# A gated cross-attention kernel: paired maxima on a new plan, exponentials over two banks, earlier first keys

**Profile.** The page is one execution under the profiler, slowest core; times in us unless marked ns, Lnnn a source line. Parts: engine busy times, 40 slices in busy tenths (PEclk is TensorE's granted clock), DMA queues, the critical chain, the costliest instruction groups (busy, mean ns, idle before and its releaser), DMA issues.

```text
span 403.5 us, 13809 instructions; the slowest of 8 cores (400.0 to 403.5 us)
## 1 busy us (share of the span) xinstructions
PE 379.8 (94%) x5970; PEld 287.4 (71%) x5970; DVE 298.1 (74%) x572; ACT 253.7 (63%) x477; POOL 165.7 (41%) x162
## 2 busy tenths in 40 slices
PE   6879899999989999889999999999999999999996
PEld 5458554555444586557888898888988867788886
DVE  5769786899926577987878878788787868767443
ACT  3653588678598545866767767677676658334442
POOL 2340130049970400339765764656546696000000
PEclk9989999999999999999999999999999999999999
DMA  8966133222000100410223013130131140000000
GB/s 195 191 117 144 56 106 107 80 93 69 4 2 3 42 2 20 127 43 2 106 44 96 21 35 106 42 103 12 38 108 42 47 165 3 2 0 2 2 2 26
DMA packets 14701, 24.25 MB, mean 60 GB/s; under 512 B 1275, under 2 KB 9852, under 8 KB 14628
## 3 DMA queue, kind: packets, MB, share of 16 engines
q1 hardware_dynamic: 14225, 23.09, 20.8%
q10 hardware_dynamic: 416, 0.28, 0.3%
HBM read 17.37 MB, written 0.26 MB: 44 GB/s over the span
## 4 chain that ended last, share of the span: by engine, by line
PE 73%; DVE 13%; ACT 5%; issue 4%; DMA 3%; POOL 0%; SPq 0%; ACTq 0%; DVEq 0%; POOLq 0%
PE bank L1184 57%; PE bank L1403 13%; DVE MX L898 8%; ACT PB L658 3%; DMA U<-W1H 2%; DMA U<-ctx_t 2%; PE bank L1190 1%; PE bank L1431 1%; DVE U L984 1%; DVE WQ L984 1%; ACT ACC L551 1%; PE bank L1568 0%; DVE CTL L840 0%; DVE R L879 0%; ACT R L592 0%
## 5 line engine op out<-in xcount | busy, mean ns | idle before, releaser
L898 DVE TENSOR_REDUCE MX<-bank 128x1 f32<-128x400 f32 (+1 forms) x256 | 133.5, 569 | 45.1 <-PE bank L1184 44.2
L658 ACT ACTIVATE PB<-bank 128x512 f32<-128x512 f32 (+1 forms) x208 | 120.8, 595 | 40.6 <-PE bank L1184 38.1
L530 POOL TENSOR_TENSOR ACC<-ACC,PB 128x512 f32<-128x512 f32 (+1 forms) x77 | 106.5, 1383 | 59.5 <-DVE ACC L969 32.0
L1184 PE MATMUL bank<-U 109*32 109x512 f16 (+2 forms) x920 | 71.9, 359 | 7.9 <-ACT PB L658 2.7
L1184 PEld LDWEIGHTS bank<-U 109*32 109x32 f16 x920 | 26.5, 96 | 36.4 <-ACT PB L658 16.2
L1403 PE MATMUL bank<-PB,U 128*32 128x256 f32 (+2 forms) x520 | 49.3, 380 | 0.2 <-ACT PB L658 0.2
L1403 PE MATMUL bank<-PB,R 128*64 128x256 f32 (+1 forms) x312 | 41.7, 380 | 0.0
L1184 PE MATMUL bank<-QA,R 128*64 128x256 f16 x312 | 39.7, 273 | 0.8 <-ACT PB L658 0.5
L1184 PE MATMUL bank<-QB,R 128*64 128x256 f16 x312 | 39.7, 272 | 0.0
L1184 PE MATMUL bank<-W1H,CTH 128*64 128x128 f16 (+2 forms) x338 | 37.2, 219 | 0.0
L1184 PE MATMUL bank<-W1L,CTH 128*64 128x128 f16 (+2 forms) x338 | 37.1, 219 | 0.0
(11 more groups left out here) (195 smaller groups left out, 762.9 us busy)
## 6 DMA issues: line engine op xcount, KB each, us to landing
S<-w SPq DMA_DIRECT2D x14, 512.0 KB, 4.7
R<-R SPq DMA_DIRECT2D x12, 200.1 KB, 3.1
U<-W1H SPq DMA_DIRECT2D x6, 200.1 KB, 4.8
U<-ctx_t SPq DMA_DIRECT2D x3, 400.0 KB, 8.3
R<-wk SPq DMA_DIRECT2D x2, 512.0 KB, 3.9
R<-wv SPq DMA_DIRECT2D x2, 512.0 KB, 3.2
WQ<-wq SPq DMA_DIRECT2D x2, 512.0 KB, 3.4
WO<-wo SPq DMA_DIRECT2D x2, 512.0 KB, 4.2
```

The source lines that it names most:

```text
L530: nc.gpsimd.tensor_tensor(out=ACC[0:kr, n % 2, :], in0=ACC[0:kr, n % 2, :], in1=PB[0:kr, s % PR, :], op=ALU.add).then_inc(p_added, 1)
L658: nc.scalar.activation(PB[0:kr, s % PR, :], SBANK[s % 2][0:kr, :], ACT.Exp, scale=L.scale).then_inc(exp_done[l], 1)
L898: nc.vector.tensor_reduce(MX[:, i, qt, ch:ch + 1], MBANK[l][c % len(MBANK[l])][:, 0:w], axis=AX.X, op=ALU.max).then_inc(mx_reduced[l], 1)
L1184: last = mm(o[at:to], lhs[:, at:to], rhs, **flags)
```

**Old kernel.**

| | before |
|---|---|
| time, median of 3 (us) | 404.12 (403.73 to 405.05) |
| profiled execution: time, span of its slowest core (us) | 405.29, 403.5 |
| PE busy | 379.8 us, 94% |
| VectorE (DVE) busy | 298.1 us, 74% |
| ScalarE (ACT) busy | 253.7 us, 63% |
| GpSimd (POOL) busy | 165.7 us, 41% |
| share of the chain that ended last: PE, DVE, ACT | 73%, 13%, 5% |
| of it the maxima (DVE MX) and the exponentials (ACT PB) | 8%, 3% |

**Computes.**

```python
# x: (1, 2048, 256), ctx_1024: (1, 1601, 256), 16 heads in both attentions
x = x + tanh(g_xattn[0]) * L0_xattn(layernorm(x), ctx_1024)   # head size 16, a bias by distance, bq, bkv, bo
x = x + tanh(g_ffn[0])   * L0_ffn(layernorm(x))               # quantised 256x256 weights (FP6 blocks of 32)
x = x + tanh(g_xattn[1]) * L1_xattn(layernorm(x), ctx_1024)   # head size 64
x = x + tanh(g_ffn[1])   * L1_ffn(layernorm(x))               # 8 experts, the 2 best of each token

# both attentions
scores = einsum('bhqd,bhkd->bhqk', q, k) * scale              # L0: + bias
attn = softmax(scores, axis=-1)
out = einsum('bhqk,bhkd->bhqd', attn, v)
```

**Patch.**

- The first attention's maxima are reduced two banks at a time: 16 reductions an iteration instead of 32, each over 2 x 401 keys (neighbouring chunks share one key). The eight banks become one tensor so that a pair can be addressed as one operand.
- Its plan is a list over all three iterations, and maxima of a later iteration may be done in an earlier one; nearly all units have one pair or none.
- In the last iteration two units are scored into two neighbouring banks and one exponential covers both, with two such pairs in turn; the value products come two units later than before.
- The first keys of the second attention move from units 13 to 22 to units 3 to 15, into other banks.
- GpSimd makes the high halves of W1, in quarters, instead of VectorE, and splits three of the four parts ahead of the last two query pairs.
- 24 warm-up matmuls instead of 13 stand at PE's start.

```diff
--- before.py
+++ after.py
...
 NCH = len(CHUNKS)
+WMAX = (C - 1) // NCH
...
 class Layer:
-    def __init__(self, n, heads, scale, chunks, turn_at, den_at, out_at):
+    def __init__(self, n, heads, scale, chunks, turn_at, den_at, out_at, group):
...
         self.slot = P // heads
-        self.chunks = heads * NT * NCH
+        self.group = group
+        self.chunks = heads * NT * NCH // group
...
         self.out_at = out_at
-        starts = [sum(chunks[:u]) for u in range(self.units + 1)]
-        self.plan = [range(a, b) for a, b in zip(starts, starts[1:])]
+        self.plan, done = {}, 0
+        for s, count in enumerate(chunks):
+            last = self.chunks * (self.iters - 1)
+            self.plan[divmod(s, self.units)] = [divmod(c, self.chunks) for c in range(done, min(done + count, last))]
+            done += count
+        assert done >= last
...
         return 2 if self.n == 1 and n == self.iters - 1 else 0
+    def paired(self, n):
+        return self.n == 0 and n == self.iters - 1
...
         start, odd = s - u, self.units % 2
-        if u > LAG:
+        if u > LAG and not self.paired(n):
             return range(s - LAG - 1, s - LAG + 1) if u % 2 else range(0)
+        if self.paired(n) and u > 1:
+            return range(s - LAG - 3, s - LAG - 1) if u % 2 and u > 3 else range(0)
...
 def program(nc, a, out):
-    L0 = Layer(0, 4, D0 ** -0.5 / KSCALE, [2, 2, 2, 2, 1, 0, 1, 0, 1, 2, 2, 2, 1, 2, 2, 2, 2, 2, 2, 2], 22, 4, 12)
-    L1 = Layer(1, 2, D1 ** -0.5, [2, 2, 1, 1, 1, 1, 1, 2, 2, 2, 1], 11, 3, 8)
+    maxima = [0, 2, 0, 1, 1, 1, 0, 1, 0, 1, 1, 1, 1, 1, 1, 0, 1, 1, 0, 1, 1, 0, 1, 1, 1, 1]
+    maxima += [1, 0, 1, 1, 0, 1, 0, 0, 1, 0, 1, 0, 0, 0, 0, 1, 1, 1, 1, 1, 1, 0, 1, 1, 1, 0]
+    maxima += [2, 0, 1, 1, 0, 1, 1, 0, 1, 0, 1, 0, 0, 1, 0, 1, 1, 0, 1, 1, 0, 0, 0, 0, 0, 0]
+    L0 = Layer(0, 4, D0 ** -0.5 / KSCALE, maxima, 22, 4, 12, 2)
+    L1 = Layer(1, 2, D1 ** -0.5, 7 * [2, 2, 1, 1, 1, 1, 1, 2, 2, 2, 1, 0, 0], 11, 3, 8, 1)
...
         GE = sb("GE", [P, NEXP, NT], F32)
-        BANK = [es.enter_context(nc.psum_tensor(f"bank{i}", [P, 512], F32)) for i in range(8)]
+        BANKS = es.enter_context(nc.psum_tensor("bank", [P, 8, 512], F32))
+        BANK = [BANKS[:, i, :] for i in (0, 1, 2, 4, 5, 6, 3, 7)]
...
         estage = [S[:, :]] * (NEXP - 1) + [U[:, 0:2 * WHALF]]
-        MBANK = ([BANK[0], BANK[1], BANK[2], BANK[6]], BANK[0:2])
+        MBANK = ([BANKS[:, 2 * i:2 * i + 2, :] for i in range(2)], BANK[0:2])
...
         SBANK = BANK[3:5]
+        SPAIR = (BANKS[:, 4:6, :], BANKS[:, 0:2, :])
...
             if l == 0 and n == 0:
-                half, pair, ch, i, qt = c // 16, c // 8 % 2, c // 4 % 2, c // 2 % 2, c % 2
-                ch, i = NCH // 2 * half + ch, 2 * pair + i
-            else:
-                i, qt, ch = c // (NT * NCH), c // NCH % NT, c % NCH
-            return i, qt, ch
+                part, pair, i, qt = c // 8, c // 4 % 2, c // 2 % 2, c % 2
+                return 2 * pair + i, qt, part
+            parts = NCH // LS[l].group
+            return c // (NT * parts), c // parts % NT, c % parts
...
         SPREAD = 6
-        K1_SLOTS = {13: 0, 16: 1, 19: 2, 22: 3}
-        WARM_START, WARM_NORM, WARM_HIGH = 13, 21, 3
+        K1_SLOTS = {3: 0, 7: 1, 11: 2, 15: 3}
+        WARM_START, WARM_NORM, WARM_HIGH = 24, 21, 3
...
         AHEAD = 3
-        FIRST_K = [[1, 2, 6, 1], [6, 3, 6, 3], [6, 3, 2, 6]]
+        FIRST_K = [[6, 2, 6, 2], [6, 3, 6, 3], [6, 3, 2, 6]]
...
             pool.wait_ge(q0_lo, 2)
-            for p in range(2, PAIRS):
+            def queries0_rest(p):
...
                 pool.wait_ge(q0_rest, 2 * (p - 2) + 2)
-            for v in range(2):
-                for k in range(KC):
-                    i = 2 * v + k
+            def split_w1(v, k):
+                pool.wait_ge(w1_loaded[v], 16 * KC)
+                if (v, k) == (0, 0):
+                    pool.wait_ge(stacked_first, 48)
+                    for n in range(L0.iters):
+                        pool.wait_ge(stacked[n], 48)
+                for b in range(4):
+                    i = 4 * (2 * v + k) + b
+                    at = slice(256 * b, 256 * b + 256)
+                    nc.gpsimd.tensor_scalar(W1H[:, v, k, at], W1S[:, v, k, at], WSCALE, 0.0, ALU.mult, ALU.add).then_inc(w1_high, 1)
                     pool.wait_ge(w1_high, i + 1)
-                    for b in range(4):
-                        at = slice(256 * b, 256 * b + 256)
-                        nc.gpsimd.tensor_scalar(W1S[:, v, k, at], W1S[:, v, k, at], WSCALE, 0.0, ALU.mult, ALU.add).then_inc(w1_scaled, 1)
-                        pool.wait_ge(w1_scaled, 4 * i + b + 1)
-                        nc.gpsimd.tensor_tensor(out=W1L[:, v, k, at], in0=W1S[:, v, k, at], in1=W1H[:, v, k, at],
-                                                op=ALU.subtract).then_inc(w1_low, 1)
+                    nc.gpsimd.tensor_scalar(W1S[:, v, k, at], W1S[:, v, k, at], WSCALE, 0.0, ALU.mult, ALU.add).then_inc(w1_scaled, 1)
+                    pool.wait_ge(w1_scaled, i + 1)
+                    nc.gpsimd.tensor_tensor(out=W1L[:, v, k, at], in0=W1S[:, v, k, at], in1=W1H[:, v, k, at],
+                                            op=ALU.subtract).then_inc(w1_low, 1)
+            for p in range(2, PAIRS - 2):
+                queries0_rest(p)
+            for v, k in ((0, 0), (0, 1), (1, 0)):
+                split_w1(v, k)
+            for p in range(PAIRS - 2, PAIRS):
+                queries0_rest(p)
+            split_w1(1, 1)
...
                 kr = keys(t)
+                if L.paired(n) and u % 2 == 0:
+                    return
...
                             act.wait_ge(p_added, adds_before(bn, bt) + 1)
+                if L.paired(n):
+                    nc.scalar.activation(PB[0:kr, s % PR - 1:s % PR + 1, :], SPAIR[u // 2 % 2][0:kr, :, :], ACT.Exp,
+                                         scale=L.scale).then_inc(exp_done[l], 2)
+                    return
...
                 nc.vector.tensor_tensor(QP[rows, p, :], ACC[rows, p % 2, :], QP[rows, p, :], ALU.subtract).then_inc(q0_lo, 1)
-            def w1_to_high(v, k):
-                dve.wait_ge(w1_loaded[v], 16 * KC)
-                if (v, k) == (0, 0):
-                    dve.wait_ge(stacked_first, 48)
-                    for n in range(L0.iters):
-                        dve.wait_ge(stacked[n], 48)
-                nc.vector.tensor_scalar(W1H[:, v, k, :], W1S[:, v, k, :], WSCALE, None, ALU.mult).then_inc(w1_high, 1)
...
                 L = LS[l]
-                i, qt, ch = chunk_of(l, n, c)
-                w = CHUNKS[ch][1]
+                i, qt, part = chunk_of(l, n, c)
                 dve.wait_ge(mx_scored[l], L.chunks * n + c + 1)
-                nc.vector.tensor_reduce(MX[:, i, qt, ch:ch + 1], MBANK[l][c % len(MBANK[l])][:, 0:w], axis=AX.X,
+                if l == 0 and c == 0 and n:
+                    dve.wait_ge(m_neg[l], n)
+                bank = MBANK[l][c % len(MBANK[l])]
+                scores, axis = (bank[:, :, 0:WMAX + 1], AX.XY) if l == 0 else (bank[:, 0:CHUNKS[part][1]], AX.X)
+                nc.vector.tensor_reduce(MX[:, i, qt, part:part + 1], scores, axis=axis,
...
                     cols = MS[:, :, :, 0:64:32].rearrange("p j i h -> p h (j i)")
-                    maxima = MX[:, :, :, :].rearrange("p (h j) i c -> p h (j i) c", j=2)
+                    maxima = MX[:, :, :, 0:NCH // 2].rearrange("p (h j) i c -> p h (j i) c", j=2)
...
                     for u in range(L.units):
-                        for c in L.plan[u] if n + 1 < L.iters else ():
-                            chunk_max(l, n + 1, c)
+                        for ahead, c in L.plan.get((n, u), ()):
+                            chunk_max(l, ahead + 1, c)
...
                             add_bias0()
-                        if l == 0 and n == 1 and u >= L.turn_at:
-                            w1_to_high(*divmod(u - L.turn_at, KC))
...
                                 dve.wait_ge(fwt_done, 1)
-                                nc.vector.tensor_copy(FWT[:, :, :].rearrange("p k o -> p (k o)"), BANK[0][:, :]).then_inc(fwt_evac, 1)
+                                nc.vector.tensor_copy(FWT[:, :, :].rearrange("p k o -> p (k o)"), BANK[2][:, :]).then_inc(fwt_evac, 1)
...
                 L = LS[l]
-                i, qt, ch = chunk_of(l, n, c)
-                c0, w = CHUNKS[ch]
+                i, qt, part = chunk_of(l, n, c)
...
                             pe.wait_ge(stacked[n], 48)
-                        if c % (2 * NT * NCH) == 0:
+                        if c in (0, L.chunks // 2):
                             pe.wait_ge(q0_rest, 2 * (p - 1))
-                    last = tiled(32, o[:, 0:w], QP[0:TERMS, p, at], KP[0:TERMS, p, c0:c0 + w], start=True, stop=ch > 0)
-                    if ch == 0:
-                        last = tiled(32, o[:, P * qt:P * qt + P], XTAB[:, qt, j, :], IDP[:, p, :], start=False, stop=True)
+                    for x in range(2):
```

(41 more changed lines are left out.)

**Estimate beforehand.** No engine full where the change acts; in-order PE stops for banks ScalarE or VectorE still reads. 404.1 - 2.5 (maxima, W1) - 1.7 (last iteration) + 0.3 (warm-up) = 400.2 us, range 396.5 to 403.3 in 8 of 10 cases.

**Effect.** The edit saved 1.4% of the run time.

The changed kernel took 398.19 us (median of 4 runs, 397.53 to 401.03), beside 404.26 us for the kernel before: a ratio of 0.9855, 95% interval 0.9833 to 0.9878, 6.1 us less. The prediction was 400.2 us, in a range of 396.5 to 403.3.

A forecast was written before the change was run, and what follows sets the result against it.

The forecast's parts named there:

- the sum of 3.9 us: Whole kernel: 2.5 us from maxima and W1's move plus 1.7 us in the last iteration, less 0.3 us for warm-up.
- W1's high halves: First attention: leaving VectorE, they free 4 x 1.106 = 4.4 us of it, counted within the 2 us for iterations 0 to 2.
- What bounds the attention: Mostly 53 to 138 us: no engine is full; PE issues in order and stops for banks ScalarE or VectorE still reads.
- Paired maxima, 2 us of the sum: Iterations 0 to 2: 64 pairs save about 4.5 us of VectorE; with W1's move, 2 us of time was counted.
- also spreads them: Iterations 0 to 2: the plan also spreads the maxima; included in the 2 us, with no size of its own.
- the feared rival: GpSimd's W1 work ahead of query pairs 6 and 7, with delayed first keys, bunches last-iteration maxima: 406 us; slower 0.11.
- Double exponentials, 1.7 us: Last iteration: 13 double exponentials save 2.8 us on ScalarE; 2.3 us counted, less 0.6 us, leaves 1.7 us.
- The forecast loss at the end: End of last iteration: a longer last exponential with four value products behind it costs 0.6 us.
- The earlier keys only move: Last iteration: the second attention's first keys, placed earlier, only move; no gain or loss was counted.
- 0.5 us for pairs: Stage ahead of the first attention's iterations: paired maxima save 0.5 us.
- -0.3 for warm-up: Kernel start: 22 more warm-up records end between 10.3 and 12.4 us and add 0.3 us.
- Nothing given back: Second attention: its plan is the same, so it gives nothing back.

**Why the prediction was right, and where its steps were wrong.**

The time lay in the range, 2.0 us under the predicted 400.2 us; the sum of 3.9 us was too small, and several of its reasons didn't hold. The main cause of the gain is the new plan, the order in which the maxima stand among the units: with the old order alone put back the kernel took 404.0 to 405.1 us, the time before the change. That the sum came near is in part luck: 2.5 us of it rested on paired maxima and on taking W1's high halves off VectorE, and pairing brought nothing, while the plan, which had no price of its own, is worth 5.6 us with pairs in place.

- **What bounds the attention** was named rightly: no engine is full, PE issues in order and stops for banks that VectorE or ScalarE still reads. The Trainium skill, in "PSUM — Partial Sum Buffer", section "Engine vs sequencer instructions", says that matmuls start and complete in program order and that the other engines' queues are strictly first in, first out; the traces agree, as when seven reductions in a row of 0.90 us each let the exponentials come only two in 1.80 us. The stretches from which the prediction read the engines' shares lay beside the iterations (73 to 93 us against 67.5 to 91.2, and 115 to 138.3 against 114.0 to 136.1 on that core), but by iterations the reading is the same: on core 0 VectorE was busy for 21.02 of 23.68 us in the second, ScalarE for 18.92 of 22.10 us in the last. In the changed kernel PE, by its modelled ends, is busy for 21.55 of 21.71 us in the first iteration and 22.27 of 22.60 in the second, so little of this kind is left there.
- **Paired maxima, 2 us of the sum**: this step failed as put. It priced the pair rightly back to back (0.07 us saved; it measured 0.484 x 2 - 0.896 = 0.07) and let 4.5 us less of VectorE pay for iterations 0 to 2. All the kernel's maxima kept VectorE busy for 133.5 us before and 130.7 us after, 2.8 us less, and even that brought no time. With single reductions at the same places iterations 0 to 2 took 63.5 us against 63.95 us with pairs: pairing cost 0.4 us in the first iteration. With pairs on the old plan they took 69.6 us, more than the 68.4 us before, though the high halves of W1 had left VectorE. The Trainium skill, in "VectorE: DVE Perf Modes", section on the TRN2 errata, gives a VectorE operation that reads PSUM 120 cycles at 0.96 GHz beside its elements, 0.125 us. The traces agree roughly for single ones: for 400 elements the estimate by that page is 0.542 us, and 0.567 us was measured; but back to back about half of the fixed part is hidden: 0.484 us less 0.417 for 400 elements at that clock leaves 0.07 us.
- **The plan**: mentioned with "also spreads them", and that was the main cause of the outcome. With pairs in place the new plan is worth 5.6 us: with the old one the iterations took 22.30, 24.38 and 22.88 us, with the new one 21.69, 22.59 and 19.67. It isn't evenness: pairs at an even pace, 16 an iteration, took 72.0 us and the kernel 407 us. It is two things that need each other. The first is lending: seven pairs are done ahead, in units 22 to 25 of iterations 0 and 1, where they cost 0 to 0.12 us each; in units 23 and 24 ScalarE's copies of the maximum rows set 1.23 us a unit with or without a pair. The second is placement: fewer pairs stand in units 9 to 20 of iterations 1 and 2, where VectorE has the output's updates, PE the output and query products, and a pair less gave 0.52 to 0.64 us. Lending taken from the first units alone, on the old placement, brought 0.9 us, the placement without lending 1.6 us. Which neighbour makes a pair dear was read from a few units and not tried one by one: in the first nine units the price was 0.23 us in one plan and 0.65 us in another.
- **W1's high halves**, 4.4 us off VectorE, were folded into the same 2 us. With VectorE making them again, and GpSimd's work back in its old order, the third iteration took 21.71 us instead of 19.67, 2.0 us more, as the maxima in units 22 to 25 and in the next iteration's first units then queue behind them. GpSimd, the feared rival, had room: it was busy for 10.1, 17.8 and 12.8 us of the first three iterations' 21.7, 22.6 and 19.7, and PE had no wait for it there. Such parts don't add up, since they relieve the same queue. What this move is worth on the old plan was not tried.
- **Double exponentials, 1.7 us**: the last iteration gave 2.2 us, but not by ScalarE's saved time. A double one took 0.92 us in a row for a forecast 0.95, but the 0.587 us it was compared with held gaps: two single ones in 1.08 us show a pace of 1.08 - 0.60 = 0.48 us, so that a pair saves 0.04 us, 13 of them 0.5 us and not 2.8. The forecast loss at the end, 0.6 us for a longer last exponential, was of the right size: from its start to the output's copy it took 1.31 us before and 1.80 us after. "The earlier keys only move" failed too. Double exponentials with the second attention's first keys late, as before, took 23.49 us (about 21.3, an estimate, without a 2.2 us wait for a shared bank), single ones with these keys early 24.90, both changes 19.95, neither 22.11. With single ones two units are scored ahead, with double ones four. With two, ScalarE idled for 1.03 to 1.08 us at each of the four early keys while PE was busy with the key; with four it idled once around a key, for 0.63 us, and went from the other keys' evacuations to exponentials without a gap. The double form alone is worth about 0.8 us by that estimate, and the early keys alone lose 2.8. That the early keys need the double form was shown by the run; how much of it is the four units and how much the later value products was not separated.
- **The stage ahead of the attention, 0.5 us for pairs and -0.3 for warm-up**: neither shows in time. Its end moved from 43.33 to 43.11 us, with 3.5 and 2.2 us between cores. The warm-up was priced too high: 22 more records were to take 0.13 to 0.228 us each and to end at 10.3 to 12.4 us; they took (7.47 - 5.92) / 22 = 0.07 us each on the slowest cores and ended at 9.0 us there, 8.7 to 10.0 us on all. PE sat idle after them for 0.4 to 2.1 us on seven cores and 0.14 us on one, and the keys began at 9.4 to 11.1 us, before at 9.5 to 10.8, so they held up no key by anything that shows. What the warm-up may have bought is clock: from 9 to 20 us the mean granted clock was 0.69 to 0.84 on seven of the eight cores before, where 1.00 is the 2.4 GHz level, and 1.00 on seven of eight after. None of it shows at the end of the stage, and the warm-up was not tried by itself.
- **Nothing given back** held: the rest took 267.37 us before and 267.40 us after.

**What to carry to other kernels.**

Price side work by the unit in which it stands and by what stands beside it, not by its length: where another engine's fixed work already sets the pace (here 1.23 us a unit) it is nearly free, where its own engine has other work and the in-order engine must wait for its bank a pair of maxima cost 0.5 to 0.65 us. Look for the long rows of one operation without a gap in the timeline, and thin those, rather than the operation itself. A deeper store of scores and a burst of foreign work belong together: test such halves together before dropping either.

**What the runs showed of the hardware that was not expected.**

- One reduction over two PSUM banks of 401 columns took 0.993 us, where two of 400 columns in one bank, each alone, took 2 x 0.567 = 1.13 us; back to back it took 0.896 us, where two took 0.968: crossing a bank costs nothing that shows.
- Merging two operations saves only what isn't hidden between them: 0.07 us for a VectorE pair. ScalarE's pace in a row is 0.92 us for 1024 elements and 1.08 - 0.60 = 0.48 us for 512, so there it is 2 x 0.48 - 0.92 = 0.04 us.
- In the two kernels compared, the attention's stages agree within 0.1 us on all cores (in the other runs within 0.4 us, but for 1.2 us in the last iteration with late keys), while the stage with the loads ahead of them scatters by 2 to 4.4 us. A change of 0.4 us in the middle of a kernel can be read from stages where total times can't show it.
